# Second places for three weight chunks, and finished rows written in place

### What is the reference?

```python
routing_weights = jax.nn.sigmoid(x @ Wg.T)
_, top_k_index = jax.lax.top_k(routing_weights + bias, 2)
...
h1 = jnp.einsum('th,efh->tef', x, W1)
h3 = jnp.einsum('th,efh->tef', x, W3)
g = jax.nn.silu(h1) * h3 * expert_w[:, :, None]
out = jnp.einsum('tef,ehf->th', g, W2)
...
x = _layernorm(x + out)
```

### What does the change do?

Chunks 5, 6 and 7 get a staging buffer each, loaded from HBM for a step two ahead, as soon as VectorE has copied the buffer's content into the chunk's working place. That copy runs in every step that has a successor, right behind the gate of the hidden block that used the chunk last, whether or not the expert changes. The two buffers `oS` are gone: ScalarE normalizes the finished rows in place in `accS`, two hidden blocks later than before and once the partial rows' store has ended; the rows of the next step but one wait for the stores of the finished rows. GpSimd's order of issue in a step is new. Other small tables are moved in SBUF.

```diff
 NCH = 48 // CK
 NYC = FT // CK
 NEAR = 4
+AHEAD = (5, 6, 7)
 HB = (0, 1, 7)
 YB = (2, 3, 4, 5)
 REG = 2304
...
     weS = [at(f"weS{c}", w_off[c] * KB, [P, CK * 1024], BF16) for c in range(NCH)]
     xgS = [at(f"xgS{i}", 4 * i * KB, [P, D], BF16) for i in range(4)]
     accS = [at(f"accS{i}", (128, 136, 16, 24)[i] * KB, [P, D], F32) for i in range(4)]
-    oS = [at(f"oS{i}", (32 + 8 * i) * KB, [P, D], F32) for i in range(2)]
+
+    stageS = [at(f"stageS{i}", (32, 40, 156)[i] * KB, [P, CK * 1024], BF16) for i in range(3)]
     xTS = at("xTS", 144 * KB, [P, KT * SLOT], BF16)
     gTS = at("gTS", 152 * KB, [P, FT * SLOT], BF16)
-    silS = [at(f"silS{i}", (156 + i) * KB, [P, SLOT], F32) for i in range(3)]
-    sqJ = at("sqJ", 160 * KB, [P, D], BF16)
+    silS = [at(f"silS{i}", (60 + i) * KB, [P, SLOT], F32) for i in range(3)]
+    sqJ = at("sqJ", 196 * KB, [P, D], BF16)
...
             po.dma_start(out=woS[k][:], in_=wo_d[k * P:(k + 1) * P, :]).then_inc(d_wo[k], 16)
 
         def weight0(c):
-            po.dma_start(out=weS[c][:], in_=wx_d[c * P:(c + 1) * P, :]).then_inc(d_we[c], 16)
+            if c in AHEAD:
+                i = AHEAD.index(c)
+                po.dma_start(out=stageS[i][:], in_=wx_d[c * P:(c + 1) * P, :]).then_inc(d_st[i], 16)
+            else:
+                po.dma_start(out=weS[c][:], in_=wx_d[c * P:(c + 1) * P, :]).then_inc(d_we[c], 16)
+
+        def weight_ahead(s, i):
+
+            po.wait_ge(m_ok, 3 * (s - 1) + i + 1)
+            po.indirect_dma_start(
+                out=stageS[i][:], out_offset=None, in_=wx_d,
+                in_offset=bass.IndirectOffsetOnAxis(one(widU, s * NCH + AHEAD[i]), 0),
+                bounds_check=w_max, oob_is_err=False).then_inc(d_st[i], 16)
 
         def weight(s, c):
             po.indirect_dma_start(
...
                 for sub in range(2):
                     po.wait_ge(d_pw[sub], 16 * s)
             if s >= 2:
-                po.wait_ge(of_act, 2 * (s - 1))
+                po.wait_ge(d_so, 32 * (s - 1))
             for sub in range(2):
                 b = 2 * (s % 2) + sub
                 po.indirect_dma_start(
...
                 po.wait_ge(d_so, 16 * (2 * s + sub))
             po.indirect_dma_start(
                 out=out_d, out_offset=bass.IndirectOffsetOnAxis(one(recU, 4 * (2 * s + sub) + 2), 0),
-                in_=oS[sub][:], in_offset=None,
+                in_=accS[2 * (s % 2) + sub][:], in_offset=None,
                 bounds_check=tok_max, oob_is_err=False).then_inc(d_so, 16)
 
         early = NEAR + 1
...
             next_weight(3)
             if s:
                 rows(s)
-            if s:
-                finished(s - 1, 0)
+            else:
+                for i in range(3):
+                    weight_ahead(1, i)
             next_weight(4)
+            for i in range(3):
+                if s + 2 < NS:
+                    weight_ahead(s + 2, i)
+                if i == 0:
+                    if s + 2 < NS:
+                        tokens(s + 2)
+                    if s:
+                        finished(s - 1, 0)
+            next_weight(8)
+            next_weight(9)
             if s:
                 finished(s - 1, 1)
-            next_weight(5)
-            if s + 2 < NS:
-                tokens(s + 2)
-            for c in range(6, NCH):
-                next_weight(c)
+            next_weight(10)
+            next_weight(11)
         for sub in range(2):
             finished(NS - 1, sub)
         po.wait_ge(d_so, 32 * NS)
...
 
         def finish(ac, s, sub):
             q = 2 * s + sub
+            a = accS[2 * (s % 2) + sub][:]
             ac.wait_ge(fn_ok, 2 * s + 2)
-            if s:
-                ac.wait_ge(d_so, 32 * (s - 1) + 16 * (sub + 1))
-            ac.activation(out=oS[sub][:], in_=accS[2 * (s % 2) + sub][:], func=AF.Identity,
+            ac.wait_ge(d_pw[sub], 16 * (s + 1))
+            ac.activation(out=a, in_=a, func=AF.Identity,
                           bias=one(fnb, q), scale=one(frs, q)).then_inc(of_act, 1)
 
         for s in range(NS):
...
                 silu(ac, FT * s + ft)
                 if s and ft == 1:
                     root2(ac, s - 1)
-                if s and ft in (2, 3):
-                    finish(ac, s - 1, ft - 2)
+                if s and ft in (4, 5):
+                    finish(ac, s - 1, ft - 4)
             for sub in range(2):
                 ac.wait_ge(yy_ok, 8 * s + (6 if sub == 0 else 8))
                 if s or sub:
...
             dv.tensor_tensor(out=gTS[:, col(m % FT, SLOT)], in0=silS[m % 3][:], in1=ps[HB[m % 3]][:, SLOT:2 * SLOT],
                              op=ALU.mult).then_inc(gg_ok, 1)
 
+        def put(dv, s, i):
+
+            dv.wait_ge(d_st[i], 16 * (s + 1))
+            dv.tensor_copy(out=weS[AHEAD[i]][:], in_=stageS[i][:]).then_inc(m_ok, 1)
+
         def add_y(dv, s, r):
             nn, sub, c = r // 4, r // 2 % 2, r % 2
             q = 2 * s + sub
...
                     variance(dv, s - 1)
                 if s and ft == 2:
                     inverse(dv, s - 1)
-                if ft == 4 and s + 2 < NS:
+                if ft == 3 and s + 2 < NS:
                     step_rows(dv, s + 2)
+                if s == 0 and ft in (0, 1, 2):
+                    put(dv, 0, ft)
+                if more and ft in AHEAD:
+                    put(dv, s + 1, AHEAD.index(ft))
             for r in range(8):
                 if more and r % 2 == 0:
                     copy_xt(dv, 4 * s + 4 + r // 2)
...
         def hidden(pe, s, ft):
 
             m = FT * s + ft
-            pe.wait_ge(d_we[ft], 16 * (s + 1))
+            if ft in AHEAD:
+                pe.wait_ge(m_ok, 3 * s + AHEAD.index(ft) + 1)
+            else:
+                pe.wait_ge(d_we[ft], 16 * (s + 1))
             if m >= 3:
                 pe.wait_ge(gg_ok, m - 2)
             for w in range(2):
```

More of the change, by code:

```diff
@@ L180, in build @@
     accS = [at(f"accS{i}", (128, 136, 16, 24)[i] * KB, [P, D], F32) for i in range(4)]
-    oS = [at(f"oS{i}", (32 + 8 * i) * KB, [P, D], F32) for i in range(2)]
+    stageS = [at(f"stageS{i}", (32, 40, 156)[i] * KB, [P, CK * 1024], BF16) for i in range(3)]
     xTS = at("xTS", 144 * KB, [P, KT * SLOT], BF16)
     gTS = at("gTS", 152 * KB, [P, FT * SLOT], BF16)
-    silS = [at(f"silS{i}", (156 + i) * KB, [P, SLOT], F32) for i in range(3)]
-    sqJ = at("sqJ", 160 * KB, [P, D], BF16)
+    silS = [at(f"silS{i}", (60 + i) * KB, [P, SLOT], F32) for i in range(3)]
+    sqJ = at("sqJ", 196 * KB, [P, D], BF16)
     widF = at("widF", 48 * KB, [P, NS * NCH], F32)
-    widU = at("widU", 50 * KB, [P, NS * NCH], U32)
-    o190 = 52 * KB
+    widU = at("widU", 48 * KB + 1280, [P, NS * NCH], U32)
+    o190 = 48 * KB + 2560
     nE = at("nE", o190, [P, E], F32)
@@ L208, in build @@
     jnk4 = at("jnk4", o190 + 3776, [P, 2 * E], F32)
[L209 to L212, removed]
+    recS = at("recS", 48 * KB + 6400, [P, NS * 8], F32)
+    recU = at("recU", 48 * KB + 7168, [P, NS * 8], U32)
+    rec2S = at("rec2S", 48 * KB + 7936, [P, NS * 16], F32)
+    o40 = 48 * KB + 9472
     fsm = at("fsm", o40, [P, NS * 8], F32)
@@ L237, in build @@
     d_we = [S(f"d_we{c}") for c in range(NCH)]
+    d_st = [S(f"d_st{i}") for i in range(3)]
     d_rec = [S(f"d_rec{i}") for i in range(4)]
@@ L305, in build @@
     h_pe = S("h_pe")
+    m_ok = S("m_ok")
     y_pe = S("y_pe")
```

### What does the profiler show before the change?

One profiled execution on the slowest core, in us unless ns is written; L12 is line 12 of the kernel. 1 busy time (PEld: TensorE's weight loads), 2 busy tenths in 40 slices (PEclk: granted clock), 3 DMA queues, 4 the chain that ended last, 5 costly groups with the idle time before them and its releaser, 6 DMA issues.

```text
span 2384.0 us, 35207 instructions; the slowest of 8 cores (2345.1 to 2384.0 us)
## 1 busy us (share of the span) xinstructions
PE 2047.5 (86%) x13326; PEld 1221.0 (51%) x13326; DVE 762.9 (32%) x2160; ACT 535.9 (22%) x689; POOL 568.7 (24%) x665
## 2 busy tenths in 40 slices
PE   4789999999999699984797887996996978969975
PEld 2234444444444244443575665664774755647743
DVE  0000142374388355554222221321221222212211
ACT  1011110110121134441132222221331322213313
POOL 2111100000000101015243332442442334424320
PEclk9899999999999899996899898998998999989988
DMA  9999744434425954436769479398496794894973
GB/s 150 147 166 169 115 69 71 71 62 72 72 36 81 187 192 159 160 134 110 169 146 189 138 151 208 115 191 157 136 196 142 169 203 155 174 201 154 202 166 138
DMA packets 98613, 340.98 MB, mean 143 GB/s; under 512 B 44176, under 2 KB 44176, under 8 KB 70032
## 3 DMA queue, kind: packets, MB, share of 16 engines
q0 software_dynamic: 84144, 247.91, 56.1%
q1 hardware_dynamic: 14304, 90.81, 10.1%
HBM read 827.62 MB, written 122.29 MB: 398 GB/s over the span
## 4 chain that ended last, share of the span: by engine, by line
PE 56%; DMA 23%; DVE 6%; issue 6%; ACT 4%; another core or an unknown queue 2%; POOL 2%; DVEq 0%; ACTq 0%; POOLq 0%
PE ps L1127 26%; PE ps L1298 17%; DMA accS<-rowsH,srcU 16%; PE ps L1316 9%; DMA xring<-xpre 3%; DMA weS<-wxT 2%; PE ps L1285 1%; PE ps L1226 1%; ACT xbS L661 1%; DVE xsS L900 1%; DMA woS<-woT 1%; ACT L664 1%; DVE accS L1057 1%; DVE xbS L927 1%
## 5 line engine op out<-in xcount | busy, mean ns | idle before, releaser
L1127 PE MATMUL ps<-xT,wring 128*128 128x512 bf16 x3072 | 689.1, 383 | 24.6 <-DMA wring<-wqT 15.1
L1298 PE MATMUL ps<-xTS,weS 128*128 128x256 bf16 x5888 | 666.2, 274 | 40.4 <-issue 25.7
L1298 PEld LDWEIGHTS ps<-xTS,weS 128*128 128x128 bf16 x5888 | 576.4, 98 | 131.8 <-issue 58.3
L1127 PEld LDWEIGHTS ps<-xT,wring 128*128 128x128 bf16 x3072 | 297.4, 99 | 391.1 <-issue 50.5
L1316 PE MATMUL ps<-weS,gTS 128*128 128x512 bf16 x1472 | 366.7, 406 | 61.9 <-DMA weS<-wxT,widU 48.1
L488 POOL DMA_INDIRECT weS<-wxT,widU x264 | 262.3, 994 | 302.6 <-PE ps L1298 105.7
L1316 PEld LDWEIGHTS ps<-weS,gTS 128*128 128x128 bf16 x1472 | 147.6, 103 | 242.2 <-issue 109.7
L1057 DVE SCALAR_TENSOR_TENSOR accS<-ps,recS,accS 128x512 f32<-128x512 f32 x184 | 134.6, 749 | 366.5 <-DMA accS<-rowsH,srcU 196.9
L1226 PE MATMUL ps<-woS,yS 128*128 128x512 bf16 x1024 | 229.4, 382 | 19.6 <-DMA woS<-woT 18.5
L1047 DVE TENSOR_TENSOR gTS<-silS,ps 128x256 bf16<-128x256 f32 x184 | 77.3, 421 | 526.9 <-ACT silS L680 494.2
L706 ACT ACTIVATE sqJ<-accS 128x2048 bf16<-128x2048 f32 x46 | 87.9, 1910 | 548.3 <-DVE accS L1057 406.9
(11 more groups left out here) (193 smaller groups left out, 1185.8 us busy)
## 6 DMA issues: line engine op xcount, KB each, us to landing
rowsH<-accS SPq DMA_DIRECT2D x46, 1024.0 KB
xring<-xpre POOLq DMA_DIRECT2D x48, 512.0 KB, 8.2
wring<-wvT POOLq DMA_DIRECT2D x32, 512.0 KB, 5.2
xsS<-xtm SPq DMA_DIRECT2D x16, 1024.0 KB, 5.1
rowsH<-xsS SPq DMA_DIRECT2D x16, 1024.0 KB, 5.8
wring<-wqT POOLq DMA_DIRECT2D x24, 512.0 KB, 5.2
weS<-wxT POOLq DMA_DIRECT2D x12, 1024.0 KB
xT<-xfm POOLq DMA_DIRECT2D x16, 512.0 KB, 35.4
```

What stands on the lines that cost most here:

```text
L1127: mm = pe.matmul(out=ps[bank][:], lhsT=ring[n % NWR][:, kt * P:(kt + 1) * P], rhs=xk(c, kt), start=(kt == 0), stop=(kt == KT - 1))
L1298: mm = pe.matmul(out=ps[HB[m % 3]][:, w * SLOT:(w + 1) * SLOT], lhsT=weS[ft][:, o:o + P], rhs=xTS[:, col(kt, SLOT)], start=(kt == 0), stop ...
```

### How fast was the old version?

| what | value |
|---|---|
| time, median of 3 runs | 2410.37 us (2382.47 to 2516.18) |
| the profiled execution's own time | 2385.53 us |
| its span, slowest core | 2384.0 us (the other cores 2345.1 to 2375.7) |
| mean granted clock of the cores | 0.939 to 0.946 |
| TensorE busy | 2047.5 us (86%) |
| VectorE busy | 762.9 us (32%) |
| ScalarE busy | 535.9 us (22%) |
| GpSimd busy | 568.7 us (24%) |
| software DMA queue | 247.91 MB, packets for 56.1% of 16 engines' span |
| chain that ended last | TensorE 56%, DMA 23%, VectorE 6%, issue 6%, ScalarE 4% |

### What did the forecast say?

TensorE was taken to pace the expert steps, except around expert changes, where the software DMA queue is crowded. Gains of 94 us less 14 for rows and 22 for copies gave 58 us off 2385: 2327 us, between 2275 and 2395.

### What happened to the run time?

New time over old: 0.9614, so faster.

The changed kernel took 2320.95 us at the median of four runs (2297.98 to 2525.87), the kernel before 2396.42 us (2379.96 to 2516.18). The ratio is 0.9614, with a 95% interval of 0.9505 to 0.9723: about 4% faster. In some executions of either kernel one die has a lower granted clock, or a single core comes late, and the time is longer; the ratio leaves slow ones out, and since the profiled one has a late core (core 3, 2341.8 us against 2268.5 to 2291.6 us of the others, at a granted clock of 0.947 like theirs), I read cores 7 and 0 here. The lowest runs are 82 us apart, 2379.96 and 2297.98 us. The mean span of the eight cores fell from 2365.5 to 2289.5 us.

A forecast was written before the change was run, and what follows sets the result against it.

The forecast's parts named there:

- relief of the queue: Around a change of expert: three chunks loaded a step earlier free up to 20 us of software DMA queue per change.
- W2 waits, 48 us: Change steps: TensorE's waits for W2 chunks, 7.4 us per change and 48.1 us in all, should vanish.
- Transpose waits, 46 us less: Change steps: TensorE's 8.98 us wait at a transpose falls to 2.38 us, 6.6 us less in each of seven changes.
- a delay of the rows: Step before a change: rows behind the three moved loads may come 2 us later in seven cycles, costing 14 us.
- VectorE's copies, 22 us: Expert steps: three copies of 2.7 us each; two hide behind TensorE, the third may show by 1 us in 22 steps.
- Rows finished in place: Finished rows normalized in place: taken as even, with no gain or cost in the sum.
- The strongest way to the other side: Total bytes bound the queue, moved loads save nothing, copies add 2.7 us in 22 steps: about 2445 us; slower by over 2% 0.11.

### Why was the prediction right, and where its terms were off?

**The cause.** The kernel got faster because three of the twelve chunks of each next expert are loaded a step earlier, into a stretch where the DMA engines were 37% busy. With everything else of the change kept and those three chunks loaded directly again, the kernel took 2368.7 us at the median, ratio 0.997 to the kernel before; with one chunk staged its lowest run was 2329.3 us, 0.982 of the lowest of before, and with all three the lowest is 0.966 (ratio 0.961). The step with a change of expert shrank from 68.2 to 47.3 us. The forecast, 2327 us by relief of the queue, was right in its way and its mechanism (2320.95 us). That the number is so near is in part luck. The median of four runs lies between 2298.57 and 2343.34 us; between the lowest runs the gain is 82 us, by the mean length of the expert steps 77.5 us, and the forecast had 58. And its terms were off in both directions: of the waits, 46 us went at W2 and 15 us, not forecast, at the hidden blocks, none at the transposes; the copies took nothing; the first step lost 12 us, and TensorE was busy 25 us less.

**W2 waits, 48 us: right.** The forecast let the waits for W2 chunks vanish, and they did. The price of about 7 us of queue per chunk, an estimate from the spacing of two landings, agrees with the runs: change steps got 6.4 us shorter with one chunk staged and 7 us for each of the next two. The 15 us of waits that the hidden blocks had for their own chunks in those steps went too; the forecast did not count them.

**Transpose waits, 46 us less: wrong.** They did not fall. By the sum over the timeline they went in the change step from 8.9 us to 1.6 us, as was forecast, and in the step before it from 2.1 us to 9.1 us. Over all cores the total from 1150 us on stayed the same (77.7 us a core before, 77.5 after). The forecast took a wait of 2.38 us, and rows that landed in 20.48 us, for a quiet step's; they were of a step before a change, the very step that the moved loads reach. It did count a delay of the rows there, but at 2 us a cycle, 14 us in all; the steps before a change grew by 8.5 us each, 60 us. With loads that move nothing in place of the three, those steps went back to 47.4 us: the moved bytes cost that, and neither the copies nor the new wait for the stores do so without them. The moved loads still lie in the queue when that step begins: in one such step on core 6 the last of them landed 8.4 us after its start. The step's first four chunks stand behind them and the rows behind those; there the rows were issued at 16.2 us and took 25.9 us to land. This is the term that was most mis-sized.

**VectorE's copies, 22 us: wrong.** The forecast scaled a copy that reads PSUM, 0.686 us for 1024 columns, to 2.7 us, and let the last of the three show by 1 us in each of 22 steps. The copy from SBUF to SBUF takes 1.22 us:

```profile
L1077 DVE COPY weS<-stageS x69: 1217/1220/1455, 1122.4 to 2194.8; 128x4096 bf16<-128x4096 bf16 x69
```

(The line gives minimum, median and maximum in ns.) A quiet step is 43.5 us long with the copies and without them, so they cost nothing that shows. The Trainium skill says in "VectorE: DVE Perf Modes", under "Mode 4×_2P — both tricks at once", that a bf16 operation with one source and all operands in SBUF makes four elements a cycle; at the 0.96 GHz of that page's specifications 4096 columns would be 1.07 us, an estimate, and the trace's 1.22 us is near it. Under "Why PSUM operands drop a tier" the same page of the Trainium skill says that an operand in PSUM caps the rate at two elements a cycle. The trace agrees in kind: 1.5 columns a ns for the copy out of PSUM that was scaled, 3.4 for the copy within SBUF.

**The first step, not forecast: +12.3 us.** VectorE works in order, and its copy for the second step waits for a load that stands behind the first expert's last chunks. It waited 32.2 us on core 7, the next gate came late, and TensorE's wait at the W2 products of that step went from 13.8 to 27.6 us. That the load has nothing to move does not help: with loads that never move a byte the first step was 72.8 us long, against 74.1 us.

**The clock, not forecast: a gain.** After a wait of 9.79 us TensorE needs 5.92 us for sixteen 512-column products, against 3.62 us where nothing waits. In a change step on core 0 the mean granted clock, between the levels of 1.2 and 2.4 GHz, was 0.85 before and is 1.00 after; in the step before it, it went from 0.97 to 0.91. On balance the W2 products' busy time fell from 365.5 to 349.3 us and that of the hidden blocks from 632.5 to 623.3 us (means of the cores), 25 us in all, which I put down to the clock; no run shows it apart from the waits. The Trainium skill, "TensorE: Matmul & The Clock Gate", under "What's actually happening", tells of the same two levels: the array is throttled to 1.2 GHz after idling, and activity releases it. The trace agrees: on core 0 the mean granted clock is 0.59 over 12 us with such a wait and 0.98 over the next 12 us, which are busy throughout.

**Rows finished in place, taken as "even": not shown alone, incomplete with the rest.** With the second places left out, the new order and the in-place rows together gave a ratio of 0.997. With the second places and the old order of issue the ratio was 0.9815 against 0.9614. The forecast has no term for the order of issue; half of the gain needs it. In the old order GpSimd waits 22 us for a store that lies behind loads it issued itself, and the DMA share there is 0.82 and 0.77 against 1.01 and 1.02; that this wait makes the loss is argued, not tried by itself. Why order and in-place rows bring nothing without the second places was not tried by itself. One reason is on record: there GpSimd stood 118.7 us on core 0, in seven waits, before it could issue the rows of the change steps, until a store of finished rows had landed. That is a wait that the in-place rows brought, and a gain of the order may be hidden behind it.

**The strongest way to the other side** was that total bytes bound the queue, so that moved loads give all of their gain back. They gave 60 of 146 us back: the cycle had room, but not for all of it. With one chunk staged the steps before a change did not grow (47.3 us).

### What carries over to other kernels?

A prefetch into a second buffer pays where the queue is idle, and is charged where it still lies in the queue when the next urgent load is issued: look at the DMA share step by step, before and after, and ask what stands behind the moved bytes. An engine that issues transfers in order had better not wait for one of its own to land while there is more to issue, least of all in the crowded stretch: here the order of issue was worth half of the gain. And a load that has nothing to move still waited its turn in the queue here, 32.2 us in the first step.

### What did the runs show of the hardware that was not expected?

GpSimd's issue of an indirect transfer takes 0.99 us. On core 7, 52 of the 76 issues that meet one of VectorE's copies take longer, 1.38 to 2.29 us, and no other issue takes more than 1.1 us; the copy is at times longer too, up to 1.46 us in place of 1.22. In the kernel before, without such copies, no issue on core 7 takes more than 1.12 us. GpSimd and then VectorE on core 7:

```profile
1456.58 1.59 POOL L537 DMA_INDIRECT xgS<-xgH,recU  x1 [0.27 <-issue]
...
1460.99 1.65 POOL L498 DMA_INDIRECT stageS<-wxT,widU  x1 [0.27 <-issue]
1462.90 1.00 POOL L498 DMA_INDIRECT stageS<-wxT,widU  x1 [0.27 <-issue]
```

```profile
1456.83 1.22 DVE L1077 COPY weS<-stageS 128x4096 bf16<-128x4096 bf16 x1
1460.32 1.44 DVE L1077 COPY weS<-stageS 128x4096 bf16<-128x4096 bf16 x1
```

The issue at 1456.58 ends at 1458.17, just behind the copy's end at 1458.05. The Trainium skill, "SBUF — State Buffer", under "SBUF: two separate sides", says that a GpSimd that writes descriptors is locked out while VectorE runs a copy in a mode that uses two ports, and then starves the DMA engines. The lengthened issue agrees with it; a starving that costs time does not show here, since a quiet step with three such copies stays at 43.5 us.
